# The shared expert's product of gate and up goes from VectorE to GpSimd, and its jobs are placed anew

## The edit

VectorE's two products, which read gate and up from PSUM, go. ScalarE now reads `gate` twice (tanh, and a copy into `HID`) and `up` once (a copy into `UPC`); GpSimd makes `hid = gate*up`, `th = tanh*hid`, `hid = hid + th` in SBUF (`shared_hidden`, one gap after `up`). The factor 0.5 moves to the read of `down`. `gate` and `up` are only placed at odd gaps, further apart, `down` two gaps later, and a chunk starts after the `down` of the one before; the last two chunks start at 424 and 446 in place of 440 and 460. ScalarE waits for the product before it overwrites TH and HID, TensorE waits for it ahead of `down`.

```diff
-    NEED = {... "gate": 3, "up": 2, ...}
-    ODD = ("tile", "gu", "q", "k", "x", "v", "nm")
+    NEED = {... "gate": 2, "up": 2, ...}
+    ODD = ("tile", "gu", "q", "k", "x", "v", "nm", "gate", "up")
...
-    for c, n in zip(range(NCH), (8, 30, 54, 150, 200, 300, 440, 460)):
+    behind = 0
+    for c, n in zip(range(NCH), (8, 30, 54, 150, 200, 300, 424, 446)):
+        n = max(n, behind)
         for i in range(IC):
             n = place(n, "gate", c * IC + i) + 3
-            n = place(n, "up", c * IC + i) + 2
-        place(n, "down", c)
+            n = place(n, "up", c * IC + i) + 5
+        behind = place(n + 2, "down", c) + 1
...   # GpSimd
+            def shared_hidden(k):
+                pool.wait_ge(misc_read, IX["up", k] + 1)
+                hid = HID[:, k % IC, :]
+                o.done(nc.gpsimd.tensor_tensor(hid, hid, UPC[:, :], ALU.mult))
+                o.done(nc.gpsimd.tensor_tensor(TH[:, :], TH[:, :], hid, ALU.mult))
+                nc.gpsimd.tensor_tensor(hid, hid, TH[:, :], ALU.add).then_inc(shared_done, 1)
...
+                if job(n - 1)[0] == "up":
+                    shared_hidden(job(n - 1)[1])
...   # ScalarE
                 if kind == "gate":
-                    nc.scalar.activation(TH[:, :], bank, ACT.Tanh, scale=0.5).then_inc(gate_th, 1)
+                    if k:
+                        act.wait_ge(shared_done, k)
+                    nc.scalar.activation(TH[:, :], bank, ACT.Tanh, scale=0.5)
+                    nc.scalar.activation(HID[:, k % IC, :], bank, ACT.Copy).then_inc(misc_read, 1)
+                if kind == "up":
+                    nc.scalar.activation(UPC[:, :], bank, ACT.Copy).then_inc(misc_read, 1)
...   # VectorE
-                if kind == "gate":
-                    dve.wait_ge(gate_th, k + 1)
-                    nc.vector.scalar_tensor_tensor(HID[:, k % IC, :], TH[:, :], 1.0, PS[:, 7, :], ALU.add,
-                                                   ALU.mult).then_inc(misc_read, 1)
-                if kind == "up":
-                    dve.wait_ge(misc_ps, IX[kind, k] + 1)
-                    dve.wait_ge(misc_read, IX["gate", k] + 1)
-                    nc.vector.scalar_tensor_tensor(HID[:, k % IC, :], HID[:, k % IC, :], 0.5, PS[:, 7, :], ALU.mult,
-                                                   ALU.mult).then_inc(misc_read, 1)
...
-                    nc.vector.tensor_tensor(RES[:, t, :], RES[:, t, :], PS[:, 7, :].rearrange("p (t d) -> p t d", t=TC),
-                                            ALU.add).then_inc(misc_read, 1)
+                    nc.vector.scalar_tensor_tensor(RES[:, t, :], PS[:, 7, :].rearrange("p (t d) -> p t d", t=TC), 0.5, RES[:, t, :],
+                                                   ALU.mult, ALU.add).then_inc(misc_read, 1)
...   # TensorE
                 if kind == "down":
+                    pe.wait_ge(shared_done, IC * (k + 1))
```

More of the change, by code:

```diff
@@ L43, in build_kernel @@
     ZROWS = 7
-    NEED = {"tile": 2, "gu": 2, "gate": 3, "up": 2, "down": 2, "out": 2, "rank": 2, "q": 2, "k": 2, "x": 2, "v": 2, "z": 2, "nm": 2}
-    ODD = ("tile", "gu", "q", "k", "x", "v", "nm")
+    NEED = {"tile": 2, "gu": 2, "gate": 2, "up": 2, "down": 2, "out": 2, "rank": 2, "q": 2, "k": 2, "x": 2, "v": 2, "z": 2, "nm": 2}
+    ODD = ("tile", "gu", "q", "k", "x", "v", "nm", "gate", "up")
     taken, AT = {}, {}
@@ L147, in build_kernel @@
         HID = sb("HID", [P, IC, CH])
+        UPC = sb("UPC", [P, CH])
         OSB = sb("OSB", [P, CH])
@@ L228, in build_kernel @@
         group_in = [sem(f"group_in{s}") for s in range(NBUF)]
-        gate_th, hr_done = sem("gate_th"), sem("hr_done")
+        shared_done, hr_done = sem("shared_done"), sem("hr_done")
         mxl_done, tanh_done, oh_done, place_done, score_done, tile_expert = (sem(n) for n in (
@@ L694, in read_job @@
             def read_job(kind, k):
-                if kind in ("x", "q", "k", "v", "z", "tile", "gu", "nm", "gate"):
+                if kind in ("x", "q", "k", "v", "z", "tile", "gu", "nm", "gate", "up"):
                     act.wait_ge(misc_ps, IX[kind, k] + 1)
```

## The computation

```python
xn = _layernorm(x)
x = x + attention(xn) + ffn(xn)

def ffn(h):                       # H = 128, I = 256, E = 8
    normed = _layernorm(h) * w + b
    xf = normed.reshape(-1, 128)
    top_idx = argmax(xf @ router_w); top_score = sigmoid(max(xf @ router_w))
    routed = the chosen expert on xf * top_score: (silu(xe @ g) * (xe @ u)) @ d
    shared = silu(xf @ sh_gate) * (xf @ sh_up) @ sh_down
    return h + routed + shared
```

## The kernel as it stood

| what | value |
|---|---|
| median of 3 runs | 579.77 us (579.51 to 580.89) |
| the profiled execution | 580.41 us, its span 578.7 us |
| TensorE busy | 532.5 us, 92% |
| VectorE busy | 398.5 us, 69% |
| ScalarE busy | 375.6 us, 65% |
| GpSimd busy | 341.1 us, 59% |
| chain of waits that ended last | TensorE 66%, VectorE 12%, issue 7%, GpSimd 4%, ScalarE 4% |
| granted TensorE clock | 0.98 of full speed |

### Its profile

The page is one execution under the profiler, slowest core; times in us unless marked ns, Lnnn a source line. Parts: engine busy times, 40 slices in busy tenths (PEclk is TensorE's granted clock), DMA queues, the critical chain, the costliest instruction groups (busy, mean ns, idle before and its releaser), DMA issues.

```text
span 578.7 us, 23401 instructions
## 1 busy us (share of the span) xinstructions
PE 532.5 (92%) x10088; PEld 306.5 (53%) x10088; DVE 398.5 (69%) x700; ACT 375.6 (65%) x553; POOL 341.1 (59%) x506
## 2 busy tenths in 40 slices
PE   7799898999959989999999989999999999999993
PEld 2455343544434556656656556656656666554441
DVE  7776998687644757777756667676767777897500
ACT  2551475665555757777678777775766777775783
POOL 6392522888894765544779675544454654288650
PEclk8999999999987989999999999999999999999998
DMA  6650342324133234322344234322342221111141
GB/s 166 161 149 2 120 171 84 120 67 130 49 121 88 75 112 126 117 75 58 108 135 130 58 114 128 114 71 63 95 124 81 76 72 31 26 35 47 29 140 36
DMA packets 63466, 53.59 MB, mean 93 GB/s; under 512 B 9283, under 2 KB 55427, under 8 KB 63363
## 3 DMA queue, kind: packets, MB, share of 16 engines
q1 hardware_dynamic: 58595, 46.80, 27.8%
q0 software_dynamic: 2048, 4.21, 2.5%
q10 hardware_dynamic: 2720, 1.08, 0.8%
HBM read 35.38 MB, written 16.42 MB: 90 GB/s over the span
## 4 chain that ended last, share of the span: by engine, by line
PE 66%; DVE 12%; issue 7%; POOL 4%; ACT 4%; DMA 3%; SPq 3%; POOLq 0%; DVEq 0%; ACTq 0%
PE PS L989 49%; PE PS L1148 12%; DVE MXP L838 4%; DVE MXP L835 3%; DMA QS<-NMT 2%; PE PS L1120 2%; SPq L386 2%; DVE HID L948 1%; ACT U L691 1%; POOL XN L470 1%; PE PS L1062 1%; ACT PARTS L708 1%; DVE HID L943 1%; PE PS L1080 1%; PE PS L995 1%
## 5 line engine op out<-in xcount | busy, mean ns | idle before, releaser
L838 DVE TENSOR_REDUCE MXP<-PS 128x1 f32<-128x512 f32 x464 | 309.5, 689 | 131.9 <-PE PS L989 129.7
L691 ACT ACTIVATE U<-PS 128x1024 f32<-128x1024 f32 x256 | 257.3, 1027 | 69.6 <-PE PS L989 66.1
L989 PE MATMUL PS<-KS,QS 96*32 96x512 bf16 x2204 | 217.1, 384 | 11.7 <-DVE MXP L838 5.7
L989 PE MATMUL PS<-QS,KS 99*32 99x512 bf16 x2048 | 159.7, 382 | 14.3 <-DMA QS<-NMT 11.6
L1148 PE MATMUL PS<-U,VST 128*32 128x256 f32 x2048 | 158.3, 382 | 0.6 <-ACT U L691 0.6
L989 PEld LDWEIGHTS PS<-KS,QS 96*32 96x32 bf16 x2204 | 63.5, 95 | 86.7 <-DVE MXP L838 42.4
L989 PEld LDWEIGHTS PS<-QS,KS 99*32 99x32 bf16 x2048 | 59.5, 97 | 62.2 <-DMA QS<-NMT 15.2
L1148 PEld LDWEIGHTS PS<-U,VST 128*32 128x32 f32 x2048 | 69.4, 112 | 43.1 <-issue 6.4
L519 POOL TENSOR_TENSOR GUR<-GUR 128x256 f32<-128x256 f32 x39 | 28.6, 734 | 38.9 <-ACT GUR L729 38.4
L989 PE MATMUL PS<-U,WGU 128*32 128x128 f32 x1248 | 42.4, 274 | 0.0
L610 POOL DMA_INDIRECT ZALL<-slot_y,DSTI x32 | 30.6, 957 | 18.5 <-DMA slot_y<-U 10.1
(11 more groups left out here) (137 smaller groups left out, 576.4 us busy)
## 6 DMA issues: line engine op xcount, KB each, us to landing
QS<-split_scr SPq DMA_DIRECT2D x42, 128.0 KB, 2.9
KS<-split_scr SPq DMA_DIRECT2D x42, 128.0 KB, 2.9
WGU<-in_gate_w_dram SPq DMA_DIRECT2D x39, 128.0 KB, 2.2
WGU<-in_up_w_dram SPq DMA_DIRECT2D x39, 128.0 KB, 2.4
WD<-in_down_w_dram SPq DMA_DIRECT2D x39, 128.0 KB, 2.5
split_scr<-PARTS SPq DMA_DIRECT2D x12, 384.0 KB, 3.1
U<-slot_x SPq DMA_DIRECT2D x39, 64.5 KB, 2.5
slot_y<-U SPq DMA_DIRECT2D x39, 64.0 KB, 1.6
```

The costliest lines, as they stand in the source:

```text
L691: nc.scalar.activation(PR[:, (v % 2) * 2 + hp], PS[:, 2 * hp:2 * hp + 2, :], ACT.Exp, scale=SCALE).then_inc(p_done, 1)
L838: nc.vector.tensor_reduce(MXP[:, i % 2, j // 2, j % 2:j % 2 + 1], PS[:, block_bank(m), :], AX.X, ALU.max).then_inc(a_max, 1)
L989: last = mm(dst[cols], lhsT[:, cols], rhs, **flags)
```

## Forecast, written ahead of the run

TensorE was taken to set the pace over most of the span, GpSimd from about 102 us to the first expert tile at 162 us. Sum: 579.8 + 16 + 2 - 4 = 594 us, range 583 to 604.

## Timing with the edit

Run time went up by 5.0%.

The changed kernel took 609.03 us (median of 4 runs, 606.47 to 611.86), the one before 580.05 us beside it: ratio 1.0499, 95% interval 1.0451 to 1.0548. It is slower, and the median lies above 604 us, the top of the predicted range. Some executions, of the kernel before too, are 14 to 21 us longer; in the three such ones profiled for the experiments the time goes ahead of gap 23, so they are compared by their stretches behind it, and the ratios leave them out.

The account below looks back on a forecast made before the run.

Parts of the forecast that it names:

- Slower, because GpSimd's triples among the scatters delay the first expert tile: Chunks 0 to 2, before tile 0: four triples on GpSimd's chain without slack add at least 16 us; slower 0.84.
- The price of a triple, about 4.05 us: GpSimd's three 128x512 operations per product: 1.29 us each, about 4.05 us with the steps between, 65 us in all.
- The chunk at gap 200 costs 2 us, those at 150 and 300 nothing: Between scatters and gathers: gap 200 adds 8 us to GpSimd's busy stretch, allowance 2 us; 150 and 300 find room.
- The last two chunks, among the gathers, find room: Chunks at gaps 424 and 446: GpSimd should find room for their products, so nothing was added to the sum.
- Nothing for the clock: TensorE's granted clock: the sum held no term for it.
- Relief from VectorE, 3 to 4 us: 32 products leave VectorE; TensorE's 2.8 us wait for the second, the first product and the ranking stage give 3 to 4 us.

## Review

### Why the prediction was wrong

The main cause: GpSimd's product, 1.28 us an operation and three of them (a triple) to a job, stood in the two stretches in which GpSimd also issues 32 indirect DMAs; it fell behind, and TensorE, which takes the jobs in the same order, waited. With the three operations cut to 16 of 512 columns, the rest of the product left out and all else kept, the kernel took 0.9995 of the time of the kernel before (0.9958 to 1.0032); with them whole, 1.0499. The step that failed is that the last two chunks of the shared expert, among the gathers, would find room on GpSimd; it left 14.7 us out of the sum.

- *Slower, because GpSimd's triples among the scatters delay the first expert tile: 16 us from four triples, almost whole in TensorE's wait before that tile.* Right that GpSimd has no room there, and near in size: the stretch of the scatters (gaps 23 to 87) grew by 14.13 us, and GpSimd took up the rows of the first tile 13.6 us later (174.03 us, before 160.47). The count and the place were wrong. Three triples stood between the first scatter and the tile, not four; three are 12 us. Another 1.8 us were lost before the first of them: GpSimd's first subtraction among the scatters started at 104.86 us, before the change at 102.25, with 0.85 us of the difference from before gap 23; the cause was not separated. So that 14 came near 16 is in part luck. And TensorE did not wait before the tile; it had lost the time in three waits ahead of it, 4.13 us at the first `down`, 5.01 us at a gate behind ScalarE's tanh, which had waited 7.58 us for the product before it, and 4.18 us for an exponential that was late because ScalarE had waited for GpSimd. With the triples of the first three chunks cut to 16 columns the stretch gave back 9.25 us, and they stayed to the end (598.94 us).
- *The price of a triple, about 4.05 us.* The operations took 1.28 to 1.29 us, their busy time is 61.6 us over 16 triples; right.
- *The chunk at gap 200 costs 2 us, those at 150 and 300 nothing.* From gap 87 to 420 the changed kernel took 1.75 us longer. The size held by luck, through an offset: with all triples cut to 16 columns this stretch took 336.77 us, so the length of the triples cost 4.8 us there, and all else of the change gave 3.05 us back (339.82 before).
- *The last two chunks, among the gathers, find room.* This step failed. From gap 420 to 484 the kernel took 67.55 us, not 52.81: 14.74 us, about as much again as the early loss. The rows that argued against it were there. Before the change GpSimd was busy 38.82 of those 52.81 us, and of the 14 us left 7.9 were the issue time of the gathers. So some 6 us were free, and four triples are 15.3 us busy. They could not have fitted without delay, although each `down` stood 7 gaps behind the last `up` of its chunk. With the triples of these two chunks alone cut to 16 columns the stretch took 56.55 us.
- *Nothing for the clock.* This was left out of the sum without a reason given. After idle times of 4 to 5 us TensorE ran at half clock for a while; over the stretch of the gathers the same matmuls took 3.61 us more of busy time. That is a quarter of its loss.
- *Relief from VectorE, 3 to 4 us.* Not shown. With GpSimd's operations cut short, everything else of the change together came to nothing, between 2.4 us faster and 1.9 slower. The kernel before with the new places alone differs from that by the product's leaving VectorE, the copies and the short operations; it took 1.0014 to 1.0079 of the time before, the other 0.9958 to 1.0032, and these overlap.

The sum of 594 us (579.8 + 16 + 2 - 4) lacked the 14.7 us of the gathers, and took off 4 us that did not come.

### What to carry to other kernels

Where all engines walk one list of jobs, an engine at 59% of the span is not free: take its load stretch by stretch, and compare the free time of each, the issue time of its DMAs taken off, with what is to be moved there, before asking whether the engine that gives the work away was the one that anybody waited for. Here VectorE was rid of 32 operations, and for the second 16 of them TensorE had waited 2.8 us in all. And a change that is priced in one busy stretch should be priced in the same way in every other stretch where the same kind of load returns; here the gathers mirror the scatters.

### What the runs showed of the hardware

The long waits of the changed kernel cost TensorE more than their length. The engines' busy time and the granted clock (the third number from the end) in the changed kernel, ahead of the wait for one `down`, over the idle time, over the `down` itself, and behind it:

```profile
536.00:544.00 8.00, 7.99 (x136) 4.27 (x128) 6.73 (x11) 6.75 (x9) 6.61 (x9) 1.00 0.13 35
544.20:548.80 4.60, 0.00 (x0) 0.00 (x0) 0.11 (x1) 0.88 (x1) 4.42 (x4) 0.74 0.11 29
548.93:552.50 3.57, 3.56 (x68) 3.56 (x72) 0.00 (x0) 0.00 (x0) 2.88 (x3) 0.50 0.13 37
553.00:560.00 7.00, 6.93 (x109) 3.12 (x104) 5.95 (x11) 3.66 (x5) 6.34 (x6) 0.98 0.16 40
```

The clock was 1.00 ahead of the wait. After 4.93 us without a matmul it stood at 0.50, that is at 1.2 GHz, all through the `down`, and was back at 0.98 behind it. The 64 matmuls took 3.64 us; in the kernel before they took 1.95 us at 1.00, so this one cost 1.69 us on top of the wait. The three `down` jobs that had waited over 4 us took 3.42, 3.64 and 3.29 us. The Trainium skill, "TensorE: Matmul & The Clock Gate", section "What's actually happening", has the clock drop to half after an idle time; these rows agree.
